# Rows of 21 expert tiles kept on the chip, table pieces moved behind the attention sums, empty rows written once at the end

**Trace summary.** One profiled execution on the slowest core, in us unless ns is written; L12 is line 12 of the kernel. 1 busy time (PEld: TensorE's weight loads), 2 busy tenths in 40 slices (PEclk: granted clock), 3 DMA queues, 4 the chain that ended last, 5 costly groups with the idle time before them and its releaser, 6 DMA issues.

```text
span 757.3 us, 31256 instructions
## 1 busy us (share of the span) xinstructions
PE 723.3 (96%) x11650; PEld 593.6 (78%) x11650; DVE 541.8 (72%) x1398; ACT 529.3 (70%) x1943; POOL 529.7 (70%) x857
## 2 busy tenths in 40 slices
PE   7889999999999999999999999999999997888994
PEld 5678888888888888888888888888888886666663
DVE  3667787877777777777777778877777777457563
ACT  2478777777777777777777787777787774564452
POOL 4667677777777777777778777777777764536554
PEclk9999999999999999999999999999999998899998
DMA  6000002111111000000000000000000001243430
GB/s 246 13 10 9 16 11 62 39 34 31 39 37 39 18 17 25 25 25 25 25 24 25 25 16 14 17 18 16 14 10 9 11 10 33 75 161 104 124 106 20
DMA packets 24850, 29.84 MB, mean 39 GB/s; under 512 B 3448, under 2 KB 20732, under 8 KB 24704
## 3 DMA queue, kind: packets, MB, share of 16 engines
q1 hardware_dynamic: 21200, 20.03, 8.7%
q0 software_dynamic: 2784, 6.56, 2.5%
q10 hardware_dynamic: 720, 1.26, 0.5%
HBM read 16.82 MB, written 11.47 MB: 37 GB/s over the span
## 4 chain that ended last, share of the span: by engine, by line
PE 89%; ACT 3%; DVE 3%; issue 2%; POOL 1%; DMA 1%; SPq 0%; POOLq 0%; DVEq 0%; ACTq 0%
PE P L306 9%; PE P L362 8%; PE P L321 8%; PE P L296 8%; PE P L286 7%; PE P L348 5%; PE P L334 5%; PE P L238 5%; PE P L253 4%; PE P L221 4%; PE P L380 4%; PE P L427 4%; PE P L351 2%; PE P L261 2%; PE P L388 2%
## 5 line engine op out<-in xcount | busy, mean ns | idle before, releaser
L1051 ACT ACTIVATE PX<-P,mx 128x128 f32<-128x128 f32 x512 | 183.4, 411 | 62.0 <-DVE mx L671 62.0
L1296 POOL TENSOR_TENSOR PX<-PX,mx 128x512 f32<-128x512 f32 x128 | 132.8, 1040 | 83.6 <-DVE mx L676 80.8
L1051 ACT ACTIVATION_READ_ACCUMULATOR PX<-P,mx 128x1 f32 x512 | 129.0, 252 | 0.0
L1291 POOL TENSOR_TENSOR rq<-rq,tq 128x1024 f32<-128x1024 f32 x32 | 75.4, 2355 | 30.0 <-DVE rq L635 30.0
L610 DVE TENSOR_REDUCE nmf<-P 128x4 f32<-128x512 f32 x128 | 81.2, 677 | 10.5 <-PE P L221 10.3
L671 DVE TENSOR_REDUCE mx<-P 128x4 f32<-128x512 f32 x128 | 79.7, 682 | 8.8 <-PE P L321 8.8
L1015 ACT ACTIVATE PS<-P 128x512 f32<-128x512 f32 x128 | 69.8, 612 | 22.2 <-PE P L242 22.2
L1286 POOL TENSOR_TENSOR rk<-rk,tk 128x1024 f32<-128x1024 f32 x32 | 75.5, 2360 | 0.2
L296 PE MATMUL P<-cxT,wk 128*128 128x128 f32 x512 | 71.6, 284 | 0.0
L306 PE MATMUL P<-cT,wq 128*128 128x128 f32 x512 | 69.9, 287 | 0.4 <-ACT cT L1035 0.4
L286 PE MATMUL P<-wvT,cxT 128*128 128x512 f32 x128 | 69.1, 621 | 0.0
(11 more groups left out here) (155 smaller groups left out, 1813.5 us busy)
## 6 DMA issues: line engine op xcount, KB each, us to landing
xrow<-z_xs SPq DMA_DIRECT2D x39, 136.0 KB, 2.1
ew<-in_ew SPq DMA_DIRECT2D x9, 384.0 KB, 3.6
z_xs<-c SPq DMA_DIRECT2D x8, 408.0 KB, 3.9
x<-in_x SPq DMA_DIRECT2D x32, 64.0 KB, 2.5
cxT<-in_ctxT SPq DMA_DIRECT2D x31, 64.0 KB, 1.8
z_xs<-c SPq DMA_DIRECT2D x8, 136.0 KB, 1.9
out<-yst,xrow POOLq DMA_INDIRECT x39, 2.3
tab<-in_tab SPq DMA_DIRECT2D x1, 512.0 KB, 7.7
```

The costliest lines, as they stand in the source:

```text
L1051: t = act.activation(PX[(4 * b + r) % 6][:, c, :], p[:, c * 128:c * 128 + 128], ACT.Exp, bias=m[:, 0, r, c:c + 1], scale=1.0, accum_out=m[ ...
L1291: pool.tensor_tensor(rq[b % 2][:, :, :, :], rq[b % 2][:, :, :, :], tq[:, :, :, :], ALU.add).then_inc(S["p_q"], 1)
L1296: pool.tensor_tensor(X[:, :, :], X[:, :, :], mx[b % 3][:, 2, r, :].rearrange("p (h a) -> p h a", a=1).to_broadcast([128, 4, 128]), ALU.mul ...
```

**Old kernel.**

- median of three runs: 761.75 us
- the profiled execution, its own time: 759.43 us
- its span in the profile: 757.3 us
- TensorE matmul busy: 723.3 us (96%)
- VectorE, ScalarE, GpSimd busy: 541.8, 529.3, 529.7 us (70 to 72%)
- TensorE busy and granted clock, 600 to 620 us: 19.83 of 20 us, 1.00
- the same, 620 to 640 us: 15.34 of 20 us, 0.90
- the same, 640 to 660 us: 16.68 of 20 us, 0.76
- the same, 660 to 680 us: 17.38 of 20 us, 1.00
- the same, 680 to 700 us: 18.29 of 20 us, 1.00
- the same, 700 to 720 us: 18.65 of 20 us, 0.91
- the same, 720 to 740 us: 20.00 of 20 us, 1.00
- SyncE issues 12 row tiles: from 639.14 us, 13.03 us
- SyncE issues 8 writes of empty rows: from 671.32 us, 9.81 us
- SyncE issues the next 13 row tiles: from 687.82 us, 23.50 us
- first and last scatter to the output start: 684.7 and 750.2 us

**Computes.**

```python
x = x + self_attention(layernorm(x))            # 16 heads of 8, residual inside too
x = x + cross_attention(layernorm(x), ctx)      # 16 heads of 64, rope, window of 32
x_ = layernorm(x)                               # router and experts
idx = argmax(x_ @ router.T)                     # one of 8 experts for each token
y  = expert[idx](x_)                            # silu(gate) * up, then down: 256 hidden
ys = shared_expert(x_)                          # the same for all tokens
x  = x + y + ys
```

**Modification.** The ring of row tiles grows from 12 to 21: nine more buffers are laid into the space of the weights `wk`, `wvT` and `wq`, and their loads wait until the last matmul with these weights is done. All 21 loads of the first chunk are issued in one place instead of 12 there and 9 behind stores. The ring of results grows from 4 to 8, and the wait for an earlier store moves from VectorE's `x_y` to GpSimd's `x_send`. Empty rows are written behind the final counts (one tile for each expert, 136 KB, instead of three, 408 KB, behind batch 29), and the wait for them moves from the scatter of batch 30 to the first load of the second chunk. In VectorE's order `f_experts` and `f_rows`, which compute the tables of the first chunk, now stand together behind both `d_ox` (the sums of the attention's halves) instead of around the second one.

```diff
--- before.py
+++ after.py
@@ -23,13 +23,15 @@
 TILES = [CHUNKS[0] - 7, NT - CHUNKS[0] + 7]
 
 
-LOOP = dict(xt=13, xg=10, xr=8, xy=6, xl=21)
+LOOP = dict(xt=13, xg=10, xr=8, xy=6)
 FIRST = [sum(CHUNKS[:k]) for k in range(len(CHUNKS))]
 TILE0 = [sum(TILES[:k]) for k in range(len(CHUNKS))]
 
 
 ROW, ID, RES = 272, 128, 144
 PER = 4
+
+XR = 21
 EW = 768
 MOST = 36
 C2 = 640 + 2 * MOST
@@ -40,7 +42,7 @@
             xr0=1, xr1=2, xr2=1, xr3=0, xrt0=4, xrt1=5, xt0=2, xt1=6, xt2=0, xt3=0, xtt0=0, xy0=1, xy1=2, xy2=7,
             xy3=3, xyt0=6, xyt1=7)
 WARM = {('a', 0): 36}
-S0, PERIODS = 28, 46
+S0, PERIODS = 28, 45
 
 
 SEMS = """d_c1 d_cb d_c2 d_wkE d_wkO d_wv0 d_wv1 d_wq d_wo d_we d_ex d_tab d_ze d_pad v_pad
@@ -133,7 +135,11 @@
         xsT = ring("xsT", 3, [128, 128])
         xth = ring("xth", 3, [128, 256])
         xhT = ring("xhT", 3, [128, 2, 128])
-        yst = ring("yst", 4, [128, 128])
+        yst = ring("yst", 8, [128, 128])
+
+        xrow += [wk[:, :, :, :].rearrange("p e c n -> p (e c n)")[:, ROW * i:ROW * i + ROW] for i in range(3)]
+        xrow += [wvT[:, :, :].rearrange("p t n -> p (t n)")[:, ROW * i:ROW * i + ROW] for i in range(3)]
+        xrow += [wq[:, :, :, :].rearrange("p e c n -> p (e c n)")[:, ROW * i:ROW * i + ROW] for i in range(3)]
 
         ident, winT, bv = c1[:, 0:128], c1[:, 128:512], c1[:, 512:640]
         bqk, jm = c1[:, 640:642], c1[:, 642:646]
@@ -145,7 +151,6 @@
         woutT, bo, fill, tri = c2[:, 0:128], c2[:, 128:256], c2[:, 256:256 + ROW], c2[:, 528:592]
         tri = tri.rearrange("p (a b) -> p a b", a=8)
         rtT, experts, ids = c2[:, 592:600], c2[:, 600:608], c2[:, 608:640].bitcast(U32)
-        empty = fill.rearrange("p (a d) -> p a d", a=1)
         steps, tiles = c2[:, 640:640 + MOST], c2[:, 640 + MOST:640 + 2 * MOST]
         ewf = ew[:, 0:NE, :].rearrange("p e n -> p (e n)")
 
@@ -392,7 +397,7 @@
 
             def f_pos(b):
                 until = [(S["v_pse"], b + 1)]
-                if b == NB - 3:
+                if b == NB - 1:
                     until.append((S["v_pad"], 1))
                 if b + 1 in (FIRST[1], NB):
                     until.append((S["v_cnt"], chunk(b) + 1))
@@ -413,7 +418,7 @@
                 if j == 0:
                     pe.wait_ge(S["d_ex"], 16 * NE)
                 pe.wait_ge(S["d_xr"][j % 12], 16 * (j // 12 + 1))
-                pe.transpose(p[:, 0:128], xrow[j % 12][:, 0:128], ident[:, :]).then_inc(S["t_xt"], 1)
+                pe.transpose(p[:, 0:128], xrow[j % XR][:, 0:128], ident[:, :]).then_inc(S["t_xt"], 1)
 
             def place(j):
                 at[j] = pe.value_load(exg[0:1, j:j + 1], min_val=0, max_val=7 * EW)
@@ -818,9 +823,9 @@
 
             def x_y(j):
                 dve.wait_ge(S["t_xy"], j + 1)
-                if j >= 4:
-                    dve.wait_ge(S["d_out"][j % 4], 16 * (j // 4))
-                dve.tensor_tensor(yst[j % 4][:, :], bank(xbank("xy", j))[:, 0:128], xrow[j % 12][:, RES:RES + 128],
+                if j >= 8:
+                    dve.wait_ge(S["d_out"][j % 4], 16 * (j // 4 - 1))
+                dve.tensor_tensor(yst[j % 8][:, :], bank(xbank("xy", j))[:, 0:128], xrow[j % XR][:, RES:RES + 128],
                                   ALU.add).then_inc(S["v_xy"], 1)
 
             first(a_stats, 0)
@@ -927,12 +932,12 @@
                 batch(r_q3, s - 4)
                 batch(r_q1, s - 4)
                 batch(d_ox, s - 5, 1)
-                batch(f_experts, s - 7)
                 batch(a_stats, s)
                 batch(d_ox, s - 5, 0)
+                batch(f_experts, s - 7)
+                batch(f_rows, s - 7)
                 batch(a_km, s - 2)
                 batch(a_v, s - 2)
-                batch(f_rows, s - 7)
                 batch(d_max, s - 4, 0)
                 batch(d_max, s - 4, 1)
                 tile(x_y, "xy", s - 36, 1)
@@ -1319,16 +1324,16 @@
                 pool.wait_ge(S["p_pos"], b + 1)
                 pool.wait_ge(S["s_er"], b + 1)
                 pool.wait_ge(S["v_fy"], b + 1)
-                if b == NB - 2:
-                    pool.wait_ge(S["d_pad"], 16 * NE)
                 pool.indirect_dma_start(out=A["z_xs"], out_offset=bass.IndirectOffsetOnAxis(ap=pos[:, b:b + 1], axis=0),
                                         in_=er[b % 4][:, :], in_offset=None).then_inc(S["d_sc"][b % 4], 16)
 
             def x_send(j):
                 pool.wait_ge(S["v_xy"], j + 1)
+                if j >= 4:
+                    pool.wait_ge(S["d_out"][j % 4], 16 * (j // 4))
                 pool.indirect_dma_start(
-                    out=A["out"], out_offset=bass.IndirectOffsetOnAxis(ap=xrow[j % 12][:, ID:ID + 1].bitcast(U32), axis=0),
-                    in_=yst[j % 4][:, :], in_offset=None, bounds_check=128 * NB - 1,
+                    out=A["out"], out_offset=bass.IndirectOffsetOnAxis(ap=xrow[j % XR][:, ID:ID + 1].bitcast(U32), axis=0),
+                    in_=yst[j % 8][:, :], in_offset=None, bounds_check=128 * NB - 1,
                     oob_is_err=False).then_inc(S["d_out"][j % 4], 16)
 
             pool.memset(ones[:, :], 1.0).then_inc(S["p_init"], 1)
@@ -1428,14 +1433,12 @@
                 sp.dma_start(cxT[b % 4][:, :], A["ctxT"][b]).then_inc(S["d_cx"][b % 4], 16)
 
 
-
             def pads(b):
-                if b == NB - 3:
+                if b == NB - 1:
                     sp.wait_ge(S["v_pad"], 1)
                     for e in range(NE):
-                        row = sp.value_load(padr[0:1, e:e + 1], min_val=128 * CAP * e, max_val=128 * (CAP * e + CAP - 3))
-                        sp.dma_start(A["z_xs"][bass.ds(row, 384), :].rearrange("(t p) d -> p t d", p=128),
-                                     empty.to_broadcast([128, 3, ROW])).then_inc(S["d_pad"], 16)
+                        row = sp.value_load(padr[0:1, e:e + 1], min_val=128 * CAP * e, max_val=128 * (CAP * e + CAP - 1))
+                        sp.dma_start(A["z_xs"][bass.ds(row, 128), :], fill).then_inc(S["d_pad"], 16)
 
 
             def nobody(s):
@@ -1457,10 +1460,23 @@
                         b = FIRST[c] + CHUNKS[c] - 1 - i
                         sp.wait_ge(S["d_sc"][b % 4], 16 * (b // 4 + 1))
                     sp.wait_ge(S["v_ex"], 2 * c + 2)
+                if j == TILE0[1]:
+                    sp.wait_ge(S["d_pad"], 16 * NE)
                 if j >= 12:
-                    sp.wait_ge(S["d_out"][j % 4], 16 * (j // 4 - 2))
+                    sp.wait_ge(S["d_xr"][j % 12], 16 * (j // 12))
+                if 12 <= j < 15:
+                    sp.wait_ge(S["t_kE"], NB)
+                    sp.wait_ge(S["t_kO"], NB)
+                elif 15 <= j < 18:
+                    sp.wait_ge(S["t_v0"], NB)
+                    sp.wait_ge(S["t_v1"], NB)
+                elif 18 <= j < XR:
+                    sp.wait_ge(S["t_qE"], NB)
+                    sp.wait_ge(S["t_qO"], NB)
+                if j >= XR:
+                    sp.wait_ge(S["d_out"][(j - XR) % 4], 16 * ((j - XR) // 4 + 1))
                 row = sp.value_load(exr[0:1, j:j + 1], min_val=0, max_val=128 * (NE * CAP + NE - 1))
-                sp.dma_start(xrow[j % 12][:, :], A["z_xs"][bass.ds(row, 128), :]).then_inc(S["d_xr"][j % 12], 16)
+                sp.dma_start(xrow[j % XR][:, :], A["z_xs"][bass.ds(row, 128), :]).then_inc(S["d_xr"][j % 12], 16)
 
             def next_x(b):
                 if b + 3 < NB:
@@ -1470,13 +1486,9 @@
                 if b + 4 < NB:
                     load_cx(b + 4)
 
-            def next_r(j):
-                if j + 12 < TILES[0]:
-                    load_r(j + 12)
-
             def first_r(b):
                 if b == FIRST[1] - 1:
-                    for j in range(12):
+                    for j in range(TILES[0]):
                         load_r(j)
 
 
@@ -1508,13 +1520,9 @@
             for s in range(PERIODS):
                 weights(s)
                 nobody(s)
-                tile(next_r, "xl", s - 37, 0)
                 batch(next_x, s - 2)
-                tile(next_r, "xl", s - 37, 1)
                 batch(next_cx, s - 3)
                 batch(first_r, s - 7)
-                tile(next_r, "xl", s - 38, 2)
-                tile(next_r, "xl", s - 38, 3)
                 batch(pads, s - 6)
             for j in range(TILE0[1], NT):
                 load_r(j)
```

**Estimate beforehand.** TensorE, 96% busy, was taken to bound the kernel. Gains of 4 us at the first chunk's tables and 4.3 us at the row loads sum to 8.3 us; less a little for new short waits, 754 us, range 748.5 to 760.

**Effect.** The kernel needs nearly the same time, 0.38% less.

The changed kernel takes 760.38 us (median of 20 runs, 757.44 to 762.47) against 762.40 us before (20 runs, 758.58 to 765.97): a ratio of 0.9962, 95% interval 0.9947 to 0.9977. By this ratio the change is worth 2.9 us (1.8 to 4.0), where 8.3 were summed. It is an estimate from all the runs and not the quotient of the two medians, which lie 2.0 us apart.

What follows compares the result with a forecast made beforehand.

Steps and rivals of the forecast that it cites:

- the reorder: First chunk's tables: copying ahead of them frees TensorE's bank earlier and shortens its idle time and score matmuls; 4 us gain.
- the ring: Tiles behind the last batch: 21 early row loads remove TensorE's 2.8 us row wait and about 1.5 us of slow matmuls; 4.3 us.
- TensorE would resume at once: First chunk's tables: with the copy ahead of them, TensorE resumes near 634.1 us instead of idling 3.46 us.
- the tables would still end when they had: First chunk: tables still end near 638 us because GpSimd's adds stay; row loads still start at 639.1.
- TensorE would reach the transpose of the first row tile 7 us earlier: First chunk's row transpose: TensorE gets there by about 639 us instead of 645.95.
- wait some 2.5 us there: At the first row transpose TensorE waits some 2.5 us, as the first rows land near 641.5 us; 4 us gain, not 6.
- The second half of the term: Behind the row wait: two matmuls take 1.84 us against 0.86 and the next double too; about 1.5 us more to gain.
- their pace: GpSimd's sends of output tiles: 0.98 us each plus 0.55 us of issue, just under TensorE's 1.63 us per tile.
- The strongest way to the other side: Empty-row writes hold SyncE, tile 21 comes late, TensorE waits several us and its clock falls; end near 763 us.
- the forecast 687: SyncE's eight empty-row writes start near 687 us and end near 697; tile 21 lands near 702, before its transpose near 705.

**Why the prediction was wrong: the reorder's gain came, the ring's did not.**

It forecast 754 us, 748.5 to 760, from two terms: 4 us from putting VectorE's attention sums ahead of the table work, and 4.3 us from keeping 21 row tiles on the chip. Measured were 760.38 us against 762.40, just above the range.

**The main cause.** As far as the intervals can tell, all of the measured 2.9 us comes from the reorder, and the larger ring brings nothing that can be measured. With the reorder alone the kernel ran at 0.9966 of before (0.9944 to 0.9987), with the ring and the late empty rows alone at 1.001 (0.9987 to 1.0033), with all of it at 0.9962. The ring does remove TensorE's wait for a row load. But in the same few microseconds TensorE also waits for ScalarE, which learns late that TensorE's transposes are done (one wait of 3.8 us in the trace after the change), and this holds up the stretch from the transpose of tile 12 to that of tile 16 with or without the row wait: 16.2 us with the reorder alone, 16.7 with the ring alone, 16.7 with both, 14.2 and 18.0 in two traces of the kernel before.

**The reorder, forecast 4 us: right in its main mechanism, and in size within its interval.** It was said that TensorE would resume at once, that the tables would still end when they had, and that TensorE would reach the transpose of the first row tile 7 us earlier and wait some 2.5 us there. TensorE's idle time of 3.46 us fell to 0.32, and its score matmuls start 3.1 us earlier in the schedule. Counted from the same matmul of batch 31, the table's last step ends after 25.7 us, as before (25.6), though the compare starts 2.1 us later. The wait did not come: TensorE reaches that transpose 4.5 us earlier (after 29.0 us instead of 33.5) and finds the row there. By the forecast's own figures the idle time (3.46 us) and the shorter score matmuls (1.90 us instead of 3.76) make only 5.3 us of the 7. That the 4 us fitted nevertheless is in part luck. At tile 12 the traces of the reorder alone and of the whole change stand 3.7 to 4.9 us ahead of the two of the kernel before. By whole runs the reorder is worth 2.6 us (1.0 to 4.3).

That the tables end no later although they start later was read from GpSimd's adds. The first two rows are from the trace before, the third from the one after:

```profile
631.59 2.35 POOL L1291 TENSOR_TENSOR rq<-rq,tq 128x1024 f32<-128x1024 f32 x1 [1.92 <-DVE rq L635]
...
634.16 2.34 POOL L1286 TENSOR_TENSOR rk<-rk,tk 128x1024 f32<-128x1024 f32 x1
...
639.33 2.44 POOL L1291 TENSOR_TENSOR rk<-rk,tk 128x1024 f32<-128x1024 f32 x1
```

The compare took 2.30 us when it started behind the first of these adds (at 631.83), and 0.33 us after the change, when it started 0.10 us ahead of the third (at 639.23). The next step then took 2.32 us beside that add. The Trainium skill, "SBUF — State Buffer", section "SBUF: two separate sides", says that GpSimd shares a pair of SBUF ports with a VectorE instruction that runs in a two-port mode or reads two inputs from SBUF, under an exclusive lock: whichever starts first holds the pair for the whole instruction. By that rule the rows of 2.3 us are waiting, not work, and these traces agree with it: 0.33 against 2.30 us for the same operation.

**The ring, forecast 4.3 us: this step failed.** It took a wait of 2.8 us and the slow matmuls behind it from one trace and counted them as the whole price of that place. Two things were wrong with that.

First, the trace was of an execution of 759.43 us, 3 us under the median of 20, and it lacked stalls that all six other traces with the scatters in them show there. A second trace of the kernel before (765.15 us) has 18.0 us for the stretch instead of 14.2. In it the row wait is 1.5 us, beside other waits of TensorE of 2.1 and 1.4 us, and ScalarE waits 4.56 us on a report of TensorE.

Second, removing one wait does not help where another ends at the same time. With the ring alone TensorE does not wait for rows and waits 3.0 us for `xhT`, ScalarE's copy of the second transposes, which the down matmuls read. The clock falls to the lower level behind that wait just as it did behind the row wait: 0.91 between 700 and 720 us in both. The second half of the term was tied to "TensorE idles here", not to the row load.

**What holds the stretch up: GpSimd's scatters to the output.** They run in bursts of four and five, 1.28 us apart, as GpSimd catches up: in the changed kernel the first result is written at 676.1 us, and its scatter starts at 685.3. Replacing the first 14 in the changed kernel by plain copies of the same bytes (which leaves these output rows out) took the stretch from 16.7 to 10.2 us, kept the clock at its upper level (1.00 instead of 0.91 between 700 and 720 us), and brought the kernel to 0.9855 of before (0.9821 to 0.9888), some 8 us under the changed kernel. This is the stretch in which the ring was to bring its 4.3 us. The forecast had looked at the scatters only by their pace (0.98 + 0.55 us against 1.63 us per tile; in the bursts the gap is 0.30 us). Two rivals fell: with the empty rows written early, as before, the time stayed at 0.9971 of before and TensorE still waited 3.3 us; with VectorE's second tables three tiles later the stall stayed between tiles 14 and 15, and the time was 0.999 of before. That last trace has one more burst, and behind it TensorE waits once more for `xhT`, 1.1 us at 715.7.

**The strongest way to the other side, late empty rows that starve tile 21, the first of the second chunk, did not happen.** The eight writes started at 697.05 us instead of the forecast 687; 5.3 us of that are the lag that this execution had already at batch 31. They took 12.0 us instead of 9.8. The loads of the second chunk began at 711.48, and TensorE waited for none of them.

**What stays open.** How a burst of scatters delays TensorE's reports was not shown, nor whether the matmuls or only their signals are late. The plain copies differ from the scatters in their addresses, in how GpSimd issues them and in their pace. Nor do the bursts always do it: the first trace of the kernel before has the same bursts and no late report of more than 0.02 us behind them. Whether the ring pays once the scatters are out of the way was not tried.

**What to carry to other kernels.**

A wait in a trace is worth its length only if nothing else ends at the same moment: before counting it, look at what every engine of that loop would do next without it, and look at a second execution, above all where the profiled one is faster than the median. Work of an off-path engine can be moved behind a copy that frees a bank of TensorE at no cost if that work was itself only waiting. Where several engines idle at once on signals that come late, look for bursts of indirect stores just ahead too: here they, and not the wait that the profile named, held the stretch up.

**What was not expected of the hardware.**

TensorE's matmuls can release their readers late: in the changed kernel the transposes whose rows end, by the profile's model, at 701.1 us released ScalarE at 704.41, and in the second trace of the kernel before ScalarE waited 4.56 us in the same place. With plain copies of the same 64 KB tiles this was not seen; behind bursts of scatters it was, in six of the seven traces that have them.

Instructions that the change does not touch do not repeat either. In the first 50 us the granted clock, whose levels are 1.2 and 2.4 GHz, was 0.97 in the trace before and 0.90 in the one after, and from 0.90 to 1.00 over all eight traces. In the trace after, TensorE also waits 1.1 and 1.2 us near 214 and 221 us, where the one before has no wait. The mark in batch 31 falls between 612.4 and 618.0 us; the clock at the start alone does not explain that, as the trace with 1.00 has it at 615.2.
